# br added to x in place on VectorE, and the first expert slots loaded before the last scatters

## What was changed

The bias br is no longer added by a matmul of two rows into the attention's bank. It is spread over all partitions by its load, and VectorE adds it to x in place once x has been normalised; each attention matmul then starts and ends its own accumulation, and the preparation of br's two rounded parts goes away. On TensorE the ranking of a unit comes behind the transposes of the probabilities. On VectorE the reciprocal of the softmax's sums comes ahead of the statistics, on ScalarE the exponentials come ahead of the copy of the transposed rows. EARLY goes from 5 to 3. Dummy matmuls stand at the start, behind two early passes, and, 24 in place of 44, right behind the count. The rows that the first seven units gave to the first expert are counted apart; slots among the first eight that those rows fill are loaded when seven units have been scattered, the others when all eight have. The cut diff leaves out the declarations of tiles and semaphores, the preparation of br's parts (`round_br` on ScalarE, `split_br` on VectorE) and most unchanged lines.

```diff
...
     LOADED_FIRST = 3
-    EARLY = 5
+    EARLY = 3
     ROW = P + 2
...
     LAST_RING = 4
+    FILLED_FIRST = 8
     DEST, WEIGHT = P, P + 1
...
         SCATTERS = K * TPU
+        ROWS_FILLED = 16 * SCATTERS * (NU // 2 - 1)
+        ROWS_ALL = 16 * SCATTERS * (NU // 2)
         block = ctx.enter_context(nc.Block())
         def at_least(eng, semaphore, value):
...
                     sp.wait_ge(pads_in, 16 * (E + SPARE))
-                    for i in range(2):
-                        sp.wait_ge(scattered[i], 16 * SCATTERS * (NU // 2))
+                    sp.wait_ge(scattered[0], 16 * SCATTERS * (NU // 2))
+                if isinstance(s, int) and s < FILLED_FIRST:
+                    rows = sp.value_load(rows_needed[0:1, s:s + 1], min_val=ROWS_FILLED, max_val=ROWS_ALL)
+                    wait_in_front(sp, waited_sp, (scattered[1], rows))
+                elif isinstance(s, int) and s == FILLED_FIRST:
+                    sp.wait_ge(scattered[1], ROWS_ALL)
                 sp.dma_start(xs[b][:], sorted_rows[ds(first, P), :]).then_inc(xs_in[b], 16)
...
                 last.then_inc(mix_ps, 1)
-            def spread_br(u):
-                at_least(pe, x1_ready, u.n)
-                pe.wait_ge(br_ready, 1)
-                nc.tensor.matmul(bank[4][:].rearrange("p (t c) -> p t c", t=TPU), ones_row[:],
-                                 br_parts[:].unsqueeze(1).broadcast_to([2, TPU, C]), start=True, stop=False)
             def attend(u):
                 pe.wait_ge(mix_sb, u.n + 1)
+                at_least(pe, x1_ready, u.n)
                 for t in range(TPU):
...
                     last = nc.tensor.matmul(o, probs[u.par][VDIM:P, m, s * P:(s + 1) * P],
-                                            mix[VDIM:P, m * C:(m + 1) * C], start=False, stop=(t == TPU - 1))
+                                            mix[VDIM:P, m * C:(m + 1) * C], start=True, stop=True)
                 last.then_inc(attn_ps, 1)
             def transpose_tn(u):
...
+            def count_rows(o, done):
+                nc.tensor.matmul(o, all_ones[:], seen[:], start=True, stop=True).then_inc(done, 1)
             def rank(u):
...
                 last.then_inc(rank_ps, 1)
-            def keep_busy(n):
+            def keep_busy(n, o=bank[7]):
                 for _ in range(n):
-                    nc.tensor.matmul(bank[7][:].rearrange("p (a b) -> p a b", a=4), all_ones[:],
+                    nc.tensor.matmul(o[:].rearrange("p (a b) -> p a b", a=4), all_ones[:],
                                      all_ones[:].unsqueeze(1).broadcast_to([P, 4, P]), start=True, stop=True)
             def iteration(i):
                 later, new, old, rated = i.shift(2), i.shift(1), i.shift(-1), i.shift(-2)
+                if exists(i):
+                    transpose_probs(i)
                 if exists(rated):
+                    if rated.n == NU - 1:
+                        pe.wait_ge(rows_ready, NU - 1)
+                        count_rows(bank[7][:, E:2 * E], counts_ps)
                     rank(rated)
                 if exists(i):
-                    transpose_probs(i)
-                    spread_br(i)
                     weigh_tokens(i)
...
                     route(old)
+                if i.n in (-1, 0):
+                    keep_busy(8)
             pe.wait_ge(dve_consts, 2)
+            keep_busy(10)
             pe.wait_ge(pool_consts, POOL_CONSTS)
...
             pe.wait_ge(rows_ready, NU)
-            nc.tensor.matmul(bank[7][:, 0:E], all_ones[:], seen[:], start=True, stop=True).then_inc(counts_ps, 1)
+            count_rows(bank[7][:, 0:E], counts_ps)
+            keep_busy(24, bank[0])
             pe.wait_ge(table_ready, 1)
-            pe.wait_ge(scattered[0], 16 * SCATTERS * (NU // 2))
-            keep_busy(44)
             pe.wait_ge(early_lo_ready, EARLY)
...
         def _(act):
...
                 act.dma_start(dst, src).then_inc(proj_in, 16)
-            for dst, src in ((br_row[:], br.partition_broadcast(2)), (wg[:], Wg)):
+            for dst, src in ((br_all[:], br.partition_broadcast(P)), (wg[:], Wg)):
                 act.dma_start(dst, src).then_inc(small_in, 16)
...
             def normalise_x(u):
...
                     copy_products()
-                    round_br()
                 if exists(i):
...
                     copy_wq()
+                if exists(new):
+                    exp_kv(new)
                 if exists(old):
...
                 if exists(new):
-                    exp_kv(new)
+                    normalise_probs(new)
                 if exists(old):
                     exp_gap(old)
-                if exists(new):
-                    normalise_probs(new)
                 if 0 <= i.n < E - EARLY:
...
+            def add_br(u):
+                if u.n == 0:
+                    dve.wait_ge(small_in, 16 * 2)
+                dve.wait_ge(xn_ready, u.n + 1)
+                x = x_all[:, ds(u.n * TPU, TPU), :]
+                nc.vector.tensor_tensor(x, x, br_all[:].unsqueeze(1).broadcast_to([P, TPU, C]),
+                                        ALU.add).then_inc(br_added, 1)
             def add_mix_bias(u):
...
             def add_x(u):
+                dve.wait_ge(br_added, u.n + 1)
                 dve.wait_ge(attn_ps, u.n + 1)
...
                 if exists(i):
+                    add_br(i)
                     add_mix_bias(i)
...
                     max_kv(new)
-                if i.n == -1:
-                    split_br()
                 if exists(i):
                     add_x(i)
+                if exists(new):
+                    invert_sums(new)
+                if exists(i):
                     stats_of_x1(i)
...
                     choose_pair(old)
-                if exists(new):
-                    invert_sums(new)
-                if exists(old):
                     choose_experts(old)
...
                 after(ins, table_steps, chain[0])
-            dve.wait_ge(counts_ps, 1)
+            dve.wait_ge(counts_ps, 2)
             nc.vector.tensor_copy(count_i[:], bank[7][0:1, 0:E]).then_inc(count_ready, 1)
+            nc.vector.tensor_copy(filled_up[:], bank[7][0:1, E:E + 1].broadcast_to([1, RING]))
             link(nc.vector.tensor_scalar(count_up[:], bank[7][0:1, 0:E], float(P - 1), None, ALU.add))
+            link(nc.vector.tensor_single_scalar(filled_i[:], filled_up[:], P.bit_length() - 1, ALU.arith_shift_right))
+            nc.vector.tensor_copy(filled_f[:], filled_i[:])
             link(nc.vector.tensor_single_scalar(tiles_i[:], count_up[:], P.bit_length() - 1, ALU.arith_shift_right))
...
             link(nc.vector.tensor_tensor(slot_in[:], iota_s[:], slot_first[:], ALU.subtract))
+            nc.vector.tensor_tensor(is_filled[:], iota_s[:, 0:RING], filled_f[:], ALU.is_lt)
             link(nc.vector.tensor_scalar(slot_base[:], slot_e[:], float(REGION), None, ALU.mult))
+            link(nc.vector.tensor_scalar(rows_needed[:], is_filled[:], -float(ROWS_ALL - ROWS_FILLED), float(ROWS_ALL),
+                                         ALU.mult, ALU.add))
             nc.vector.scalar_tensor_tensor(out=slot_row[:], in0=slot_in[:], scalar=float(P), in1=slot_base[:],
...
                                         w_down[:].bitcast(F32)[:, e, :, 0, :], ALU.subtract).then_inc(early_lo_ready, 1)
-            for landed, experts in ((early_in, range(LOADED_FIRST)), (late_in, range(LOADED_FIRST, EARLY))):
-                pool.wait_ge(landed, EXPERT_LOADS)
-                for e in experts:
-                    round_early(e)
-                for e in experts:
-                    split_early(e)
+            pool.wait_ge(early_in, EXPERT_LOADS)
+            for e in range(EARLY):
+                round_early(e)
+            for e in range(EARLY):
+                split_early(e)
             run_units(iteration)
...
```

More of the change, by code:

```diff
@@ L99, in build @@
     LAST_RING = 4
+    FILLED_FIRST = 8
     DEST, WEIGHT = P, P + 1
     assert IMG == 2 * P and C == P and 2 * DIM == P and 2 * VDIM == P and NU % 2 == 0
-    assert E == NU and LOADED_FIRST <= EARLY < E
+    assert E == NU and LOADED_FIRST == EARLY < E
     x_tok = x.rearrange("b h w c -> (b h w) c").rearrange("(b p s) c -> p b (s c)", p=P, s=2)
@@ L138, in build @@
         wr = sb("wr", [DIM, C])
[L139 to L144, removed]
+        br_all = sb("br_all", [P, C])
         wq_t = sb("wq_t", [DIM, C])
@@ L210, in build @@
         slot_expert = sb("slot_expert", [1, NS], I32)
+        filled_up = sb("filled_up", [1, RING], I32)
+        filled_i = sb("filled_i", [1, RING], I32)
+        filled_f = sb("filled_f", [1, RING])
+        is_filled = sb("is_filled", [1, RING])
+        rows_needed = sb("rows_needed", [1, RING], I32)
         ring_up = sb("ring_up", [1, RING])
@@ L256, in build @@
         proj_in = sem("proj_in")
-        br_hi_ready = sem("br_hi_ready")
-        br_ready = sem("br_ready")
-        br_steps = sem("br_steps")
+        br_added = sem("br_added")
         inv_ready = sem("inv_ready")
```

## The computation

```python
# per image, n = 256 tokens; ln_c normalises over the channels
xn = ln_c(x)
q, k, v = xn @ Wq + bq, xn @ Wk + bk, xn @ Wv + bv          # 64 wide
out = (q^T softmax(k, over tokens)) mixed by softmax(v, over tokens)
x1 = x + out @ Wr + br
# then, for every token
t = ln_t(x1)
top_logits, top_idx = top_k(t @ Wg, 2); w = softmax(top_logits)
result = x1 + sum over the two experts e of w_e * (silu(t @ W1[e]) * (t @ W3[e] + b3[e])) @ W2[e]
```

## Where the time went without the edit

| what | value |
|---|---|
| median of 3 runs (lowest to highest) | 339.49 us (338.77 to 341.09) |
| the profiled execution: its time, its span | 340.92 us, 339.2 us |
| busy share of the span: TensorE, VectorE, ScalarE, GpSimd | 78%, 66%, 54%, 56% |
| front stage, 40 to 60 us: TensorE, VectorE, ScalarE busy; granted clock | 15.61, 13.51, 11.91 of 20 us; 0.50 |
| 130 to 145 us: TensorE, GpSimd busy; granted clock | 3.48, 11.01 of 15 us; 0.50 |
| expert stage, 165 to 310 us: TensorE busy; granted clock | 143.55 of 145 us; 1.00 |
| load of one slot's rows: count, size, issue to landing | 71, 65.0 KB, 1.8 us |

### Its profile

How to read it: one execution, slowest core, us unless ns; L and a number is a source line. 1 busy time by engine, 2 the same in 40 slices (tenths; PEclk the granted TensorE clock), 3 DMA queues, 4 the chain that set the end, 5 groups by cost and what they waited for, 6 DMA issues and landing times.

```text
span 339.2 us, 7244 instructions
## 1 busy us (share of the span) xinstructions
PE 265.3 (78%) x1570; PEld 225.7 (67%) x1571; DVE 224.0 (66%) x772; ACT 184.2 (54%) x472; POOL 189.2 (56%) x241
## 2 busy tenths in 40 slices
PE   0694977979779672189999999999999999999200
PEld 0363746666646552135999999989999999989200
DVE  4565675676464633721888788868888788878823
ACT  2735664645463333011777677767776777767200
POOL 4098426446466474760266666656666567666800
PEclk9996555555585555569999999999999999999755
DMA  5899001011111010222222222221222212145068
GB/s 131 281 303 342 9 8 56 24 39 42 32 56 36 30 55 31 84 81 55 68 72 63 57 66 63 64 63 47 62 62 62 61 49 72 46 136 171 31 222 281
DMA packets 31759, 29.77 MB, mean 88 GB/s; under 512 B 5058, under 2 KB 29444, under 8 KB 31604
## 3 DMA queue, kind: packets, MB, share of 16 engines
q1 hardware_dynamic: 24208, 18.11, 18.8%
q0 software_dynamic: 4320, 8.92, 8.0%
q10 hardware_dynamic: 3204, 2.44, 2.2%
HBM read 17.45 MB, written 12.01 MB: 87 GB/s over the span
## 4 chain that ended last, share of the span: by engine, by line
PE 64%; DMA 9%; DVE 8%; POOL 6%; issue 5%; SPq 3%; ACT 2%; POOLq 0%; DVEq 0%; ACTq 0%
PE bank L671 6%; PE bank L672 6%; PE bank L673 6%; PE bank L689 6%; PE bank L679 6%; PE bank L693 5%; POOL result_rows L1259 4%; PE bank L549 4%; PE bank L588 4%; PE bank L573 4%; PE bank L533 4%; PE bank L613 4%; DMA x_all<-x_dram 3%; DMA w_all<-result_rows 3%; DMA w_all<-L_ffn_W_dram 3%
## 5 line engine op out<-in xcount | busy, mean ns | idle before, releaser
L1216 POOL DMA_INDIRECT sorted_rows<-row_buf,position x64 | 61.9, 968 | 51.6 <-issue 40.1
L1259 POOL DMA_INDIRECT result_rows<-w_all,xs x71 | 70.9, 999 | 21.1 <-issue 19.8
L1254 POOL TENSOR_TENSOR w_all<-y_parts 128x128 f32<-128x128 f32 x71 | 32.8, 462 | 46.3 <-ACT y_parts L877 46.2
L671 PE MATMUL bank<-w_up,xs_hi 128*128 x142 | 53.8, 379 | 0.0
L1139 DVE TENSOR_TENSOR w_all<-bank,b_all 128x384 f32<-128x384 f32 x71 | 39.5, 556 | 20.4 <-PE bank L673 20.2
L872 ACT ACTIVATE act_hi<-bank 128x384 fp32r<-128x384 f32 x71 | 34.9, 492 | 28.1 <-PE bank L679 27.0
L672 PE MATMUL bank<-w_up,xs_lo 128*128 x142 | 48.0, 338 | 0.0
L673 PE MATMUL bank<-w_up,xs_hi 128*128 x142 | 47.9, 338 | 0.0
L1159 DVE TENSOR_TENSOR act_lo<-bank,act_hi 128x384 fp32r<-128x384 f32 x71 | 39.0, 550 | 6.7 <-issue 6.0
L689 PE MATMUL bank<-w_down,act_hi 128*128 x213 | 42.7, 309 | 0.8 <-ACT y_parts L877 0.8
L1147 DVE TENSOR_TENSOR act_rows<-w_all 128x384 f32<-128x384 f32 x71 | 39.6, 558 | 2.5
(11 more groups left out here) (146 smaller groups left out, 450.9 us busy)
## 6 DMA issues: line engine op xcount, KB each, us to landing
xs<-sorted_rows SPq DMA_DIRECT2D x71, 65.0 KB, 1.8
w_all<-result_rows SPq DMA_DIRECT2D x16, 256.0 KB, 4.1
x_all<-x_dram SPq DMA_DIRECT2D x8, 256.0 KB, 3.0
out_dram<-w_all ACTq DMA_DIRECT2D x8, 256.0 KB, 4.1
w_all<-L_ffn_W_dram SPq DMA_DIRECT2D x2, 960.0 KB, 6.8
b_all<-L_ffn_b_dram SPq DMA_DIRECT2D x1, 1536.0 KB, 9.9
w_all<-L_ffn_W_dram SPq DMA_DIRECT2D x2, 576.0 KB, 5.0
result_rows<-w_all,xs POOLq DMA_INDIRECT x71, 2.3
```

The costliest lines, as they stand in the source:

```text
L671: nc.tensor.matmul(o, xs_hi[s.par][:], w[0], start=True, stop=False)
L1216: nc.gpsimd.indirect_dma_start(out=sorted_rows.ap(), out_offset=bass.IndirectOffsetOnAxis(ap=position[u.par][:, c:c + 1], axis=0), in_=row ...
L1259: nc.gpsimd.indirect_dma_start(out=result_rows.ap(), out_offset=bass.IndirectOffsetOnAxis(ap=xs[s.ring][:].bitcast(I32)[:, DEST:DEST + 1], ...
```

## On the chip

Faster: a run takes 2.2% less time than it did.

| | before | after |
|---|---|---|
| median of 10 runs (lowest to highest), us | 341.02 (338.77 to 342.87) | 335.23 (330.64 to 336.92) |
| ratio of times, 95% interval | 1 | 0.978 (0.973 to 0.983) |
| profiled execution: its time, its span, us | 340.92, 339.2 | 334.16, 332.0 |

The ratio leaves out the three slowest runs of the kernel after (336.04 to 336.92 us), which count as slow ones; with them in, the quotient of the two medians is 0.983, or 5.8 us. By the interval the kernel is faster by 5.9 to 9.3 us at the time of before; 14.5 us were forecast, and 335 lies just outside the stated range.

The account below looks back on a forecast made before the run. Two serial stretches were taken to shorten, the front stage's chain through TensorE and the hand-over, with the long expert stage behind them untouched: 339.5 - 6 - 8.5 = 325 us, range 315 to 334.

Parts of the forecast that it names:

- the hand-over: Between front and expert stage: slots fetched at some 146.3 us, first transpose near 149, 8 to 9 us saved, 8.5 summed.
- the front: Front stage: up to 1.34 us plus some 0.15 leaves each unit's chain, 10 us over seven units, some 6 kept.
- the lower clock: Rival at expert stage: VectorE limits the front, dummies end early, first slots cost some 5 us more; kernel at 344 us.
- VectorE's slack: Front, ahead of the mix addition: 1.4 us a unit; with VectorE's added work, about half the front's saving is kept.

## Afterwards

### Why the prediction was right in direction and wrong in size

**The main cause.** The kernel got 2.2% faster because two serial stretches shortened. From the count of the rows to the end of the expert stage 177.10 us became 173.05; the hand-over part of the change alone, put on the kernel before, made it 1.1% (0.7 to 1.5%) faster. And the six regular passes of the front went from 85.06 to 79.76 us, of which a later start took 1.76 us back. The prediction named both stretches; it had 8.5 us for the hand-over where 4.05 came, and 6 us for the front where 3.3 came (1.76 and 0.28 lost, 5.30 won). The front's share is read from the two traces and from what the hand-over alone leaves over; the changed front was not run on the old hand-over.

**The hand-over was mis-sized, and this is the step that failed.** It said that the first slots' rows could be fetched some 0.7 us behind the table, that the first transpose would start about 3 us after that, and that this starts the expert stage. Counted from the count, the first transpose did come 6.8 us earlier, but the first up matmul, which starts the first slot's expert, only 5.3 and the last matmul 4.05 us: between these three marks the gain was lost. Three things stood in between. The first load went out 2.4 us behind the table, because the sync engine waited 0.9 us for padding rows to land and then read a second number for the load. TensorE transposes the second slot before it multiplies the first, so the second load counts, and the change's own second read per load put it 2.40 us behind the first: with a constant to wait for in place of that read the spacing was 1.69 us, the first up matmul came 1.08 us earlier, and the expert stage ended 1.9 us earlier after the count, the rest by a shorter time at the lower clock. And the 24 dummy matmuls ended 5.2 us before the second slot's rows were there: TensorE stood nearly idle, and its granted clock was 0.50 for the next 5.5 us. With 42 dummy matmuls the first slots ran at 1.00 and the stage ended 1.8 us earlier (1.2 us against the quickest trace with 24 and the same loads). With the constant wait, 37 dummies and br loaded later, count to last matmul was 170.25 us, 6.85 us under before: most of the 8.5. That kernel leaves out the wait for the last unit's rows in slots that the other seven units do not fill.

**The lower clock was seen, but as a rival only.** The prediction's objection was that VectorE becomes the front's limit and that, because the dummies end early, the lower clock follows TensorE into the expert stage; it set 5 us more for the first slots. The lower clock did follow, and cost 1.2 to 2.0 us; VectorE lost its slack, but it was not what most passes waited for. Part of the gain went, and not both gains, but the sum had put this clock at nothing.

**The passes were sized right by luck.** The forecast was that deleting br's matmul and moving the transposes takes up to 1.5 us out of a pass, and that VectorE gives half of it back, 6 us net. At the lower clock throughout, six passes took 87.65 us with the old front (the hand-over changed alone) and 81.35 us with the new (42 dummy matmuls): 6.3 us. VectorE's slack ahead of the mix addition did vanish, from 1.4 to under 0.1 us a unit. But what stood in the chain was ScalarE's rounding of weights, 0.83 and 0.41 us in each of the passes that round, because the copy of the transposed probabilities now waits behind it. The prediction counted the two more experts on VectorE alone and put ScalarE's part at nothing. With EARLY back at 5 the two passes that no longer round took 1.4 us less together, but the first pass took 0.77 us more, in which VectorE's small instructions ran long (one 1.74 in place of 0.17 us) while GpSimd worked on the two experts; the six came to 81.14 us, nearly the same.

**The late start was not in the prediction.** In the changed kernel's trace it took 1.76 us back. The second pass of the front waits for the late experts' weights, which ScalarE must round first; what the passes ahead of it save cannot count. With the new front the weights landed at 31.2 to 33.3 us in all six kernels that had it, with the old one at 29.7 and 29.9 us. Spreading br over 128 partitions by its load held the first x load up by 1.5 us, but loading br some 9 us later left the weights as late (32.16 us). Their last load was issued 1.2 to 4.1 us later than with the old front, and landed as fast as before; why the sync engine issued it later stays open.

### What to carry to other kernels

A load that can go out earlier starts a stage only when everything that its consumer takes ahead of its first real step is there too, here the second slot; and a wait that reads its threshold from memory lengthens each turn of an in-order queue. Dummy matmuls that keep the clock up have to last until the data come: place them by their end, not by their start. A chain that loses its limiter can go on to one that is almost as long, as here from TensorE's transposes to ScalarE's rounding, so look for the engines' second-best slack before adding up a gain.

### What the runs showed of the hardware

A number read from SBUF into the sync engine for a wait cost about 0.6 us a load (1.70 us from one load to the next in the first eight, 1.09 from the ninth on) and showed in no row of busy time. The releaser that the profile infers for such a gap was wrong: without that read the second load came 1.04 us nearer to the count, while the scatter named was issued 8.4 us behind the count in both kernels. A load of 64 KB that spreads one row of 512 B over 128 partitions held up the 256 KB loads of x issued around it by about 1.5 us (4.54 against 3.08 us in the chain; 4.13 to 4.59 in the four kernels with it, 2.81 to 3.08 in the four without). VectorE's instructions on 128x8 elements took up to 1.74 us in place of 0.17 while GpSimd split an expert's weights, and the longest ended with GpSimd's instruction; the cause was not tested apart.
